# Where the scaled queries and their shift are made in a graph attention kernel on eight cores

### What is the reference?

```python
scores = einsum('hbnd,hbdm->hbnm', f_self, f_other)
masked = a_h * scores
masked = where(masked >= 0, masked, 0.2 * masked) / sqrt(16)
masked = masked + where(a_h == 0, -1e9, 0)
attn = softmax(masked) * where(a_h == 0, 0, 1)
x = layernorm(x + relu(attn @ feats + bias))
# then three times H = A @ (X @ Wm.T) + X @ Ws.T + b (relu on the first two)
x = layernorm(x + H)
```

### Which lines change?

GpSimd makes the scaled queries straight from FS in SBUF, once per chunk, with both halves in one instruction. VectorE writes the shifts of a tile into SH, four fp16 values a row, and SyncE moves them into the shift rows of FQ with eight transfers a tile (four heads, rows 0 to 111 and 112 to 124), each of single 2-byte elements. The factor 0.25/1024 moves into the maxima. The query products, their pA slots, ScalarE's copies, Z, quarter and shift16 go. The constants are reordered, and the first projections no longer wait for all of them.

```diff
+TAKEN = 0.25 / SHIFT_SCALE
+LOWEST = -(2.0 ** 24) * TAKEN
-        extra[at + 5] = ("query", k, 0)
-        extra[at + 7] = ("query", k, 1)
-        Z = sb("Z", [P, 2, CT, 2, 128], BF16)
+        SH = sb("SH", [P, 2, CT, H], F16)
...
+            eng.wait_ge(shift_landed[k % 2], (k // 2 + 1) * CT * 8 * 16)
...
+            def place_shift(t):
+                if t % CT == 0:
+                    sp.wait_ge(quartered, t // CT + 1)
+                sp.wait_ge(shift_done, t + 1)
+                apart(sp)
+                k = t // CT
+                for h in range(H):
+                    at = SHIFT_ROW + 64 * (h % 2)
+                    for rows in ROWS:
+                        first = P * (t % CT) + rows.start
+                        sp.dma_start(FQ[at:at + 1, k % 2, h // 2, first:first + rows.stop - rows.start],
+                                     SH[rows, k % 2, t % CT, h:h + 1]).then_inc(shift_landed[k % 2], 16)
...
                     load_turned((22, 28, 40, 46).index(n))
+            for t in range(CT):
+                place_shift(t)
             for g in range(DRAIN):
                 load_rows(g + 17)
                 load_turned(g + 4)
+                for late in range(2):
+                    t, since = divmod(g - late + LEAD // PIECE_UNITS - 1, NJ)
+                    if since == NJ - 1 and CT <= t < T and late == (t % CT == 0):
+                        place_shift(t)
...
-            def query_into(bank, k, slot):
-                mm(bank[0:KR, 0:C], quarter[0:KR, 0:KR], FS[0:KR, slot, C * k:C * k + C], start=True, stop=False,
-                   skip_group_check=True)
-                for t in range(CT):
-                    last = mm(bank[0:KR, P * t:P * t + P], Z[:, k % 2, t, slot, 0:KR], shift16[0:P, 0:P],
-                              start=False, stop=(t == CT - 1), skip_group_check=True)
-                return last
...
-            pe.wait_ge(ident_step, N_IDENT)
             for e in range(len(FIRST)):
                 make(e)
+            pe.wait_ge(ident_step, N_IDENT)
...
-                    v.scalar_tensor_tensor(out=Z[:, k % 2, t % CT, :, SHIFT_ROW::64],
+                    if k >= 2 and t % CT == 0:
+                        dve.wait_ge(shift_landed[k % 2], k // 2 * CT * 8 * 16)
+                    v.scalar_tensor_tensor(out=SH[:, k % 2, t % CT, :], in0=mx[:, :], scalar=5.0, op0=ALU.mult,
+                                           in1=mx[:, :], op1=ALU.max).then_inc(shift_done, 1)
...
-                cp(FQ[0:KR, k % 2, slot, :], ring_bank(("query", k, slot))[0:KR, 0:C]).then_inc(query_copied, 1)
...
-            g.memset(Z[:, :, :, :, :].rearrange("p k t s c -> p (k t s c)"), 0.0).then_inc(ident_step, 1)
...
+            def quarter(k):
+                ...
+                if k >= 2:
+                    pool.wait_ge(sx_full, CHUNK * (k - 1))
+                apart(pool)
+                g.tensor_scalar(FQ[0:KR, k % 2, :, :], FS[0:KR, 0:2, C * k:C * k + C], 0.25, 1.0, ALU.mult, ALU.mult
+                                ).then_inc(quartered, 1)
...
+                if n == 16:
+                    quarter(0)
...
+                if s % CHUNK_STEPS == 2 and s < STEPS - CHUNK_STEPS:
+                    quarter(s // CHUNK_STEPS + 1)
```

More of the change, by code:

```diff
@@ L42 @@
 SHIFT_SCALE = 1024.0
-LOWEST = -(2.0 ** 24)
+TAKEN = 0.25 / SHIFT_SCALE
+LOWEST = -(2.0 ** 24) * TAKEN
 V = D + 1
@@ L118, in ring @@
     extra = {}
-    for k in range(1, NC):
-        at = GROUP_HEADS * (CHUNK_STEPS * k - 1) + LEAD_HALVES
-        extra[at + 5] = ("query", k, 0)
-        extra[at + 7] = ("query", k, 1)
     for c in range(NC):
@@ L147 @@
                  (0, 0, 1), (0, 1, 1), ("values", 0), ("values", 1), ("values", 2))
-        + tuple((0, slot, c) for c in range(2, NC) for slot in range(2)) + (("query", 0), ("query", 1)))
-X_MADE = len(MADE) - 2
+        + tuple((0, slot, c) for c in range(2, NC) for slot in range(2)))
+X_MADE = len(MADE)
 def splits(e):
@@ L192, in build @@
         ident16 = sb("ident16", [128, 128], BF16)
-        shift16 = sb("shift16", [128, 128], BF16)
-        quarter = sb("quarter", [128, 128], F16)
         minus_low = sb("minus_low", [128, 2, 128], F16)
@@ L258, in build @@
         shift_done = sem("shift_done")
-        query_full = sem("query_full")
-        query_copied = sem("query_copied")
+        quartered = sem("quartered")
+        shift_landed = [sem("shift_landed0"), sem("shift_landed1")]
         t_in = [sem("t_in0"), sem("t_in1")]
@@ L300, in build @@
         N_CONST = 8
-        N_IDENT = 16
+        N_LOW = 7
+        N_IDENT = N_LOW + 6
         BOUND_FIRST, BOUND_SECOND, BOUND_MEASURED, BOUND_LAST = 2, 9, 13, 17
@@ L321, in bank_b, with result_bank @@
             return pB[:, u % B_BANKS, :]
+        def result_bank(c):
+            return ring_bank(("result", c, 0))
         def place_e(u):
@@ L335, in key_rows, with queries_wait @@
             return slice(0, 64) if half == 0 else slice(64, P)
[L337 to L342, removed]
+        def queries_wait(eng, k):
+            eng.wait_ge(shift_landed[k % 2], (k // 2 + 1) * CT * 8 * 16)
         def apart(eng):
@@ L534, in make @@
                     project_values(e)
-                elif MADE[e][0] == "query":
-                    first_query(e)
                 else:
@@ L579, in ring_free @@
                     pe.wait_ge(max_done, maxima_of_half(a))
-                elif kind == "query":
-                    pe.wait_ge(query_copied, 2 * (a - 1) + b + 1)
                 elif kind == "result":
@@ L608, in half_scores @@
                    ).then_inc(sn_full, 1)
[L610 to L615, removed]
             def turn_result(c):
@@ L622, in turn_result @@
                 for t in range(CT):
-                    last = nc.tensor.transpose(ring_bank(("result", c, 0))[0:P, 128 * t:128 * t + 128],
+                    last = nc.tensor.transpose(result_bank(c)[0:P, 128 * t:128 * t + 128],
                                                OT[:, P * t:P * t + P], ident[:, :])
@@ L646, in events_after @@
                 k, since = divmod(g, CHUNK_STEPS)
-                if since == CHUNK_STEPS - 1 and k + 1 < NC and at in (5, 7):
-                    query(k + 1, at // 7)
                 if since == 3 and k >= 1 and at == 4:
@@ L709, in exponent_b @@
                     i, k, h = keys_of(v)
-                    if v % CHUNK in (0, 2):
-                        queries_wait(pe, k, h // 2)
+                    if v % CHUNK == 0:
+                        queries_wait(pe, k)
                     if on_vector(v):
@@ L905, in _ @@
             for g in range(-1, TAIL):
-                if g == 0:
-                    make(X_MADE)
-                    make(X_MADE + 1)
                 group(g)
@@ L976, in lead_maximum @@
                 pu = lead_bank(n)[0:P, :, 0:C]
-                v.tensor_tensor_reduce(pu, pu, M16[:, q % 3, :].rearrange("p (a c) -> p a c", a=2), 1.0, LOWEST,
+                v.tensor_tensor_reduce(pu, pu, M16[:, q % 3, :].rearrange("p (a c) -> p a c", a=2), TAKEN, LOWEST,
                                        ALU.add, ALU.max, cm[:, t % CM_TILES, h, 2 * jp:2 * jp + 1]
@@ L988, in half_maximum @@
                 pu = ring_bank(("half", j, 0))[0:P, 0:C]
-                v.tensor_tensor_reduce(pu, pu, M16[:, q % 3, C * a:C * a + C], 1.0, LOWEST, ALU.add, ALU.max,
+                v.tensor_tensor_reduce(pu, pu, M16[:, q % 3, C * a:C * a + C], TAKEN, LOWEST, ALU.add, ALU.max,
                                        cm[:, t % CM_TILES, h, 2 * jp + a:2 * jp + a + 1]).then_inc(max_done, 1)
@@ L999, in shift_step @@
                     k = t // CT
[L1000 to L1003, removed]
-                    v.scalar_tensor_tensor(out=Z[:, k % 2, t % CT, :, SHIFT_ROW::64],
-                                           in0=mx[:, :].rearrange("p (s a) -> p s a", a=2), scalar=5.0, op0=ALU.mult,
-                                           in1=mx[:, :].rearrange("p (s a) -> p s a", a=2), op1=ALU.max
-                                           ).then_inc(shift_done, 1)
+                    if k >= 2 and t % CT == 0:
+                        dve.wait_ge(shift_landed[k % 2], k // 2 * CT * 8 * 16)
+                    v.scalar_tensor_tensor(out=SH[:, k % 2, t % CT, :], in0=mx[:, :], scalar=5.0, op0=ALU.mult,
+                                           in1=mx[:, :], op1=ALU.max).then_inc(shift_done, 1)
             def shift_in(g, i):
@@ L1166, in between @@
                         second_layernorm(j - 1, i)
-            dve.wait_ge(ident_step, N_IDENT)
+            dve.wait_ge(ident_step, N_LOW)
             for e in range(len(FIRST)):
@@ L1213, in finish @@
                        made_bank(e)[0:P, :].rearrange("p (t h d) -> p t h d", t=GROUP, h=H)).then_inc(made, 1)
-                elif MADE[e][0] == "query":
-                    act.wait_ge(proj_full, e + 1)
-                    cp(FQ[0:KR, 0, MADE[e][1], :], made_bank(e)[0:KR, 0:C]).then_inc(made, 1)
                 else:
@@ L1241, in place_result @@
```

(30 more changed lines are left out.)

### What does the profiler show before the change?

One profiled execution on the slowest core, in us unless ns is written; L12 is line 12 of the kernel. 1 busy time (PEld: TensorE's weight loads), 2 busy tenths in 40 slices (PEclk: granted clock), 3 DMA queues, 4 the chain that ended last, 5 costly groups with the idle time before them and its releaser, 6 DMA issues.

```text
span 778.6 us, 13776 instructions; the slowest of 8 cores (774.8 to 778.6 us)
## 1 busy us (share of the span) xinstructions
PE 730.1 (94%) x4694; PEld 276.8 (36%) x4694; DVE 585.4 (75%) x1475; ACT 496.8 (64%) x979; POOL 260.0 (33%) x288
## 2 busy tenths in 40 slices
PE   6999989999999999999999999999788998999994
PEld 2254233333333333333333333333212124555542
DVE  5766879998989989999889989898657673111024
ACT  2222249998988988998989889888546772101010
POOL 3112233443345534455346444374222420000000
PEclk9999999999999999999999999999768899999998
DMA  6434454654435545355344444433111100000001
GB/s 154 106 111 126 133 147 135 164 159 128 147 113 156 158 131 154 106 155 145 116 134 137 144 138 124 145 87 103 54 53 51 52 2 1 2 1 1 1 15 26
DMA packets 33877, 78.13 MB, mean 100 GB/s; under 512 B 13396, under 2 KB 15680, under 8 KB 33808
## 3 DMA queue, kind: packets, MB, share of 16 engines
q1 hardware_dynamic: 33808, 77.25, 35.4%
HBM read 74.31 MB, written 0.77 MB: 96 GB/s over the span
## 4 chain that ended last, share of the span: by engine, by line
PE 57%; DVE 33%; issue 6%; ACT 3%; POOL 1%; POOLq 0%; DVEq 0%; ACTq 0%
DVE pA L989 17%; PE pB L884 11%; PE pO L731 10%; DVE pB L1030 9%; PE pB L716 7%; PE pB L677 5%; PE pA L606 4%; PE pB L495 3%; DVE cm L989 3%; PE pO L495 2%; PE pB L689 2%; PE pB L701 2%; PE pB L565 2%; ACT E L1262 1%; PE pO L825 1%
## 5 line engine op out<-in xcount | busy, mean ns | idle before, releaser
L1262 ACT ACTIVATE E<-pB 125x500 f32<-125x500 f32 x576 | 316.9, 597 | 64.8 <-PE pB L716 63.9
L989 DVE CUSTOM_DVE_ANT_0 pA<-pA,M 125x500 f32<-125x500 f32 x472 | 311.8, 692 | 15.2 <-PE pA L606 14.6
L1030 DVE SCALAR_TENSOR_TENSOR pB<-pB,MT 125x500 f32<-125x500 f32 x268 | 182.7, 698 | 40.8 <-PE pB L677 39.3
L716 PE MATMUL pB<-FQ,FO 49*128 49x500 f16 x576 | 202.7, 386 | 5.7 <-DVE pB L1030 5.6
L606 PE MATMUL pA<-FO,FS 49*128 49x500 f16 x472 | 180.9, 384 | 6.3 <-DVE cm L989 3.3
L1252 ACT ACTIVATE pB<-pB 125x500 f32<-125x500 f32 x308 | 177.9, 599 | 13.6 <-PE pB L677 8.1
L677 PE MATMUL pB<-FS,FO 49*128 49x500 f16 x576 | 158.6, 392 | 3.1 <-ACT E L1262 2.6
L1426 POOL TENSOR_SCALAR M<-A 125x1000 bf16<-125x1000 f32 x72 | 73.7, 1024 | 256.2 <-PE pB L716 165.2
L731 PE MATMUL pO<-E,VA 125*17 125x500 f32 x1152 | 155.9, 614 | 2.2 <-ACT OT L1234 1.4
L701 PE MATMUL pB<-MT,ident 61*125 61x500 bf16 x308 | 106.8, 401 | 0.1
L689 PE MATMUL pB<-MT,ident 64*125 64x500 bf16 x308 | 95.6, 382 | 1.5 <-ACT pB L1252 1.4
(11 more groups left out here) (155 smaller groups left out, 491.7 us busy)
## 6 DMA issues: line engine op xcount, KB each, us to landing
A<-in_adj SPq DMA_DIRECT2D x72, 437.5 KB
AT<-in_adj_turned SPq DMA_DIRECT2D x72, 437.5 KB
A<-in_adj SPq DMA_DIRECT2D x72, 50.8 KB
AT<-in_adj_turned SPq DMA_DIRECT2D x72, 50.8 KB
FO<-FO SPq DMA_DIRECT2D x12, 95.7 KB
FS<-FS SPq DMA_DIRECT2D x10, 95.7 KB
X<-in_x SPq DMA_DIRECT2D x2, 375.0 KB
out<-H SPq DMA_DIRECT2D x6, 125.0 KB
```

Source lines behind the costliest of these rows:

```text
L716: mm(bank_b(v)[:, 0:C], FO[rows_of(h % 2), h // 2, P * i:P * i + 128], FQ[rows_of(h % 2), k % 2, h // 2, :], start=False, stop=True, skip_ ...
L989: v.tensor_tensor_reduce(pu, pu, M16[:, q % 3, C * a:C * a + C], 1.0, LOWEST, ALU.add, ALU.max, cm[:, t % CM_TILES, h, 2 * jp + a:2 * jp + ...
L1030: v.scalar_tensor_tensor(out=pu, in0=pu, scalar=0.0, op0=ALU.max, in1=MT[:, e % RING, i % 2, :], op1=ALU.add).then_inc(relu_done, 1)
L1262: nc.scalar.activation(place_e(r), bank_b(r)[0:P, 0:C], ACT.Exp, scale=0.2).then_inc(exp_done, 1)
```

### How fast was the old version?

| what | before |
|---|---|
| median of three runs | 778.83 us |
| profiled execution, time | 780.42 us |
| profiled execution, span of the slowest core (core 2) | 778.6 us |
| spans of the eight cores | 774.8 to 778.6 us |
| mean granted TensorE clock of a core | 0.972 to 0.980 |
| TensorE (PE) busy | 730.1 us, 94% |
| VectorE (DVE) busy | 585.4 us, 75% |
| ScalarE (ACT) busy | 496.8 us, 64% |
| GpSimd (POOL) busy | 260.0 us, 33% |
| transfers through the hardware queue | 33808 packets, 77.25 MB |
| chain of waits | PE 57%, DVE 33%, issue 6%, ACT 3%, POOL 1% |

### What was expected?

TensorE, nearly always busy, was taken to share the pace with almost gapless VectorE and ScalarE; 778.8 us plus 12 at the first chunk minus 6 for removed products gave about 784.5 us, range 776 to 795.

### What happened to the run time?

The edit cost 4.1% of the run time.

With the change the kernel takes 811.91 us (median of four runs, 807.83 to 813.67) against 779.52 us before (now the median of four runs): a ratio of 1.0406, 95% interval 1.0391 to 1.0421, so 32 us slower. The profiled execution took 807.83 us with a span of 806.0 us on its slowest core, core 7; the eight spans lie between 801.9 and 806.0 us.

The account below looks back on a forecast made before the run.

Parts of the forecast that it names:

- TensorE's removed products: Five later chunks: two query products each and two ScalarE copies go, saving about 1.2 us a chunk, 6 us in all.
- An earlier start by about 1 us: Kernel start: TensorE's first product waits for VectorE's last constant, done at 4.64 instead of 6.09 us; about 1 us gained.
- Small transfers at 0.5 us: First chunk: 32 transfers after the lead's last factor copy make the first exponent product ready at 118.5 us, 12 us late.
- No wait at the later chunks: Later chunks: eight transfers at 0.38 us and a 2.5 us landing need about 5.5 us of about 8 us available.

### Why was the prediction wrong?

The main cause of the 32 us is that SyncE pays about 0.72 us to issue each small transfer, no less for the ones of 13 elements than for those of 112, and that TensorE stands behind series of them: 32 before the first chunk, and eight before each later one, for which it waits at four of the five. With all of them left out the kernel took 776.56 us against 811.91 us, so they cost 35.3 us, against a gain of the rest of the change of some 2.5 us. The forecast was 784.5 us with a range up to 795 us; the direction was right, the size was not. Its sum had 12 us lost at the first chunk, nothing lost at the later ones and 6 us gained; the runs gave 20.0 us, 15.4 us and 2.5 us.

- **TensorE's removed products are worth their duration, about 1.2 us a chunk and 6 us in all.** In the chunks this was fair. The copies of pO that close the first four chunks lie 89.9, 89.5 and 89.5 us apart before, and 87.9, 88.2 and 90.9 us with no shift placed, on a core whose clock fell in the last of these; a core with the full clock kept 87.9, 88.2 and 88.4 us. So 1.1 to 2.0 us a chunk. In the kernel's time only 2.5 us arrived, the earlier start included, as the slowest core then ran at a granted clock of 0.963 while its fastest, at 0.980, was 11 us ahead of the cores of before at 0.980.
- **An earlier start by about 1 us.** Right: TensorE began at 4.74 us, not 6.09 us, and the write of the lead stage's last shift began at 99.41 us, not 100.75 us. With no shift placed the first exponent product even ran at 103.78 us, 3.0 us before the 106.79 us of the kernel before, which is 1.7 us more than the earlier start gives. The first chunk's query products and their two copies, which lay in that stretch, are gone too, and the sum counted those of the five later chunks alone; that they are the whole of the 1.7 us was not tried.
- **Small transfers at 0.5 us, issued in series after the lead's last copy.** The mechanism was right and the price was too low. 32 transfers took 22.94 us, 0.72 us each. That is nearer to the 0.82 us of a factor copy, which like them has both ends in SBUF, than to the 0.38 us of a row load from HBM. The landing took 1.56 us and not 2.5 us. The first exponent product ran at 124.50 us, not at the 118.5 us of the sum: 17.7 us late and not 12. By itself this would have made the forecast some 790 us, inside its range. With the first chunk's transfers left out it ran at 104.30 us and the kernel took 791.96 us, 20.0 us less.
- **No wait at the later chunks, since eight transfers and a landing need 5.5 us and 8 us are there.** This is the step that failed: it put the later chunks' wait at nothing, and both of its sides were off. The need was priced at 0.38 us a transfer, though the same forecast took 0.5 us as likeliest and 0.82 us as possible, and at 0.82 us eight of them and the landing come to 9.1 us, over the 8 us. Measured at chunk 1, the eight took 5.67 us to issue, began 0.6 us after the shift was written, behind a load, and the product could start 1.5 us after the last issue: 7.8 us in all. The 8 us that were there (7.96 us at chunk 1) were read on the kernel before; in the changed kernel, without the query products and their copies, TensorE reached the first exponent product 5.77 us after the shift, and 5.6 us after it with no shift placed. Four waits of 2.05 to 2.60 us followed. Behind three of them the granted clock was 0.59, 0.79 and 0.60 for 8 us, behind the fourth it stayed at 1.00. With the first chunk's shifts alone not placed the kernel was 15.4 us slower than with none placed. Laid on its four waits that is 3.9 us each, where the waits themselves were 2.7 us on average.
- **Not foreseen: GpSimd's new scaling delays VectorE.** Beside it one shift write in each of the first five chunks took 0.80 to 0.87 us instead of 0.16 us, ending together with GpSimd's instruction. In the kernel that placed nothing, moving the scaling one group earlier took the write back to 0.16 us and 3.3 us off the time. In the Trainium skill, the page "SBUF — State Buffer", section "Who interferes with whom", has it that a VectorE instruction with two SBUF inputs contends with a GpSimd instruction that reads SBUF; the write has two, GpSimd's scaling reads SBUF, and the trace agrees, with 0.87 against 0.16 us.

That the queue and not the moving of data was the limit is shown twice: with 20 of the 32 first transfers issued by ScalarE the first product came 13.3 us earlier and the kernel took 800.71 us; with the same elements in half as many transfers it came 10.3 us earlier and the kernel took 789.33 us. The Trainium skill's page "Perfetto Trace Analysis", section "What "DMA-bound" means", says that the profiled window of a DMA instruction on its issuing engine is descriptor generation and not data movement. The trace agrees: the DMA engines were 0.23 busy while SyncE was issuing without a pause, and TensorE was released 1.56 us after the last issue.

Two things stay open. Why an issue of 13 elements (0.77 us) costs more than one of 112 (0.56 us) was not tried. Nor was it tried to take away the slow clock behind a wait while keeping the wait, so its share of the 3.9 us stays an estimate: with no shift placed, two cores differed by 6.8 us of half clock in one chunk, and that chunk took 90.9 us against 88.4 us, 2.5 us more; a wait of 2.05 to 2.60 us and half clock of up to 6.8 us behind it make 2 to 5 us.

### What carries over to other kernels?

A transfer of a few hundred bytes is priced by its issue on the queue, not by its bytes: count the transfers between the moment that the data is ready and the moment that it is needed, multiply by the issue time of the nearest like transfer in the trace (same kind of source and destination, not the biggest one), and add the landing. Set that against the time that the changed kernel will leave and not the one that the old kernel leaves: the 8 us of the old kernel were 5.8 us in the changed one. Halving the number gave back 22.6 of 35.3 us here with nothing else touched. And where an engine at the limit would wait even 2 us at a stage's border, look at the granted clock behind it too: three of the four waits here were followed by a stretch at half the clock, and one was not.

### What did the runs show of the hardware that was not expected?

- The issue time on SyncE differed by kind, and the smaller transfer of a kind cost more: 0.31 us for 112 rows of 4000 bytes from HBM and 0.45 us for 13 of them, 0.56 us for 112 single 2-byte elements from SBUF to SBUF, 0.77 us for 13 of them. ScalarE's queue took 16.67 us for 20 of the small ones, 0.83 us each.
- After an idle time of 2.05 us in the main stage TensorE had half its clock from 214.3 to 221.1 us although it was busy all the time. After idle times of 2.60 and 2.41 us its clock was 0.79 and 0.60 for 8 us, and after another of 2.05 us it stayed at 1.00.
- With TensorE's waits gone the cores drifted apart: spans of 763.7 to 774.9 us at clocks of 0.980 to 0.963, where the kernel before had 774.8 to 778.6 us at 0.980 to 0.972. From 460 to 560 us core 1 was granted 0.93 and core 0 0.97. The two went through the same instructions, with the same idle time of 1.30 us just before their clocks first parted at 393.0 us; why the one was granted less, no run shows.
